# Attention layer with self and cross stage: the reciprocal sums ahead of scaling, both flips in slot 2, the start reordered

## The chip, the cores and the metric

One core of one Trainium2 chip runs the whole kernel; the program uses one core only. The metric is the time of one execution in device microseconds (us), the median of several runs.

## The reference

A transformer layer on 32 sequences of 128 tokens, width 512, 16 heads of 32, in float32: self-attention, cross-attention to a context, and an MLP of inner width 2048, each behind a layer norm with learned scale and bias and each added to its input.

```
def attention(q, k, v, mask):
    scores = einsum('bhqd,bhkd->bhqk', q, k) / sqrt(32)
    scores = scores * mask - 10000.0 * (1.0 - mask)
    return einsum('bhqk,bhkd->bhqd', softmax(scores), v)

ln = layernorm(x, ln1_s, ln1_b)
q, k, v = split(ln @ w_qkv + b_qkv, 3)
x = x + attention(q, k, v, ltor_mask) @ w_ao + b_ao
q = layernorm(x, ln2_s, ln2_b) @ w_q + b_q
k, v = split(encoder @ w_kv + b_kv, 2)
x = x + attention(q, k, v, cross_mask) @ w_co + b_co
x = x + gelu(layernorm(x, ln3_s, ln3_b) @ w1 + b1) @ w2 + b2
```

## The kernel before

**Stages and groups.** The self stage, the cross stage and the MLP follow one another. The intermediate rows go through device memory. In the attention stages two sequences form a group: groups 0 to 15 are the self stage, 16 to 31 the cross stage, and they form one pipeline without a break between them. "32" and "33" (`leads(g)`) are the rows that the MLP reads first, normed ahead of time. `run` (L326) unrolls most groups and puts groups 2 to 9 and 18 to 25 in a hardware loop on each engine, where semaphore targets are worked out from a register.

**Slots.** A group has eight slots, n = 0 to 7. Slots 0 to 3 take the first sequence's four blocks of four heads, slots 4 to 7 the second's. Each engine has its own program, written out by hand as `slot(g, n, ...)`, and waits on semaphores where it needs another's result. Within an engine everything runs in the order written. For block n of a group:
- TensorE writes the scores of a sequence into four banks (L542), in slot 7 of the group before for the first sequence and in slot 3 for the second. Before that it waits for `masked`, since the banks are reused.
- VectorE scales them by the mask (`scale_scores`, L870), then adds the mask's other part and takes the row minimum of the negative in four pieces (`mask_scores`, L880).
- ScalarE takes the exponentials with their sums (L758) one slot later.
- VectorE inverts the sums (`invert_sums`, L889) two slots later, GpSimd multiplies (`normalise`, L1253), TensorE transposes the probabilities (L551), ScalarE copies them (L749), and TensorE weighs the values with them (L563) in slots 2 and 6.

Beside this, slots 4 to 7 make the next group's keys and queries (L572), slots 1 and 2 the values, and slots 0 and 3 the output product of the group before (L584). VectorE adds its residual in `output_row` (L897); `y_done` lets TensorE reuse the bank, among others for the queries of slot 4.

**Flips.** A normed row tile must be transposed before it is multiplied. TensorE transposes (`flip`, L647), ScalarE writes the high float16 half (L788), VectorE the low half (L904). Both sequences use one bank, so the second flip waits for the low half of the first (`xTl_done`). `flips` (L291) says in which slot each stands; the last argument tells whether it stands in the middle of the slot or at its end. In the self stage it is the middle of slots 2 and 3.

**Scales.** Float16 halves need scales that are powers of two, found from the largest weights and inputs on the chip. `scale_norm` (L1030) reduces the norm rows and scales them in place. `input_scales` (L1140) calls it and derives further scales; it stands in slot 3 of groups 14 and 30, behind the low half of the second flip and ahead of slot 4. Each of its small steps waits for the one before. `look_self` (L1042) finds the largest weight of the self stage's units.

**Start.** SyncE issues the loads in the order x, norm rows (each vector broadcast to 128 partitions), the keys' weights, biases, the other weights. VectorE takes statistics, scales the norm rows, norms both rows, and looks at the keys' weights after that.

The order of slot 0 to 7 on VectorE around the masks is this:

```
if n % KC == 0 and (cur if n >= 2 else prev): invert_sums(*lag(g, n, 2))
if cur: scale_scores(g, n)
if n == 1 and prev: ...wait scaled...; invert_sums(*lag(g, n, 2))
if n in (1, 4) and prev: output_row(g - 1, n // 4)
if n % KC and ...: ...wait scaled...; invert_sums(*lag(g, n, 2))
if cur: mask_scores(g, n)
```

Of the kernel before, what the change touches and what calls it, by code (L numbers as in the profile page):

```python
# [60 lines left out]
def xattn_layer(nc, a, out):  # L61
# [11 lines left out]
    KC = H // P  # L73
# [10 lines left out]
    with ExitStack() as top:  # L84
# [147 lines left out]
        def attention(st):  # L232
# [58 lines left out]
            def flips(g, n, nxt, last):  # L291

                if not nxt:
                    inside = {(gN - 1, 4): (gN, 0), (gN - 1, 5): (gN, 1), (gN, 0): (gN + 1, 0), (gN, 1): (gN + 1, 1)}
                    return [("x", *inside[g, n])] if not last and (g, n) in inside else []
                if not crosses(g + 1):
                    return [("x", g + 1, n - 2)] if not last and n in (2, 3) else []
                if opens(g + 1):
                    return [("enc" if last else "x", g + 1, n - 2)] if n in (2, 3) else []
                if last:  # L300
                    return [("enc", g + 1, 0)] if n == 2 else []
                return {0: [("x", g + 1, 0)], 2: [("x", g + 1, 1)], 3: [("enc", g + 1, 1)]}.get(n, [])
# [104 lines left out]
            with nc.Block() as block:  # L407
                @block.sync
                def _(sp):
# [104 lines left out]

                    for b in range(GB):
                        load_x(0, b)
                    load_norm(sp, SELF)
                    for c in range(KC):
                        load_raw(sp, WK, c)
                    load_params(sp, SELF)  # L520
                    for u in (WQ, WV):
                        for c in range(KC):
# [341 lines left out]
                def _(dve):  # L864
# [85 lines left out]
                    def slot(g, n, cur, prev, nxt):  # L950

                        ahead = norms_ahead(g)
                        if n == 2 and opens(g):
                            add_row(int(crosses(g)))
                        if n % KC == 0 and (cur if n >= 2 else prev):
                            invert_sums(*lag(g, n, 2))
                        if cur:
                            scale_scores(g, n)
                        if n == 1 and prev:
                            if cur:  # L960
                                dve.wait_ge(s["scaled"], at(slot_no(g, n)))
                            invert_sums(*lag(g, n, 2))
                        if n in (1, 4) and prev:
                            output_row(g - 1, n // 4)

                        if n % KC == 0 and cur and known(g, 1):
                            dve.wait_ge(s["scaled"], at(slot_no(g, n)))
                            dve.sem_inc(s["mask_begun"], 1)
                        if n % KC and (cur if n >= 2 else prev and n != 1):
                            if cur:  # L970
                                dve.wait_ge(s["scaled"], at(slot_no(g, n)))
                            invert_sums(*lag(g, n, 2))
                        if cur:
                            mask_scores(g, n)
                        if n == 2 and prev:
                            low_context(g - 1, 1)
                        if n == 6 and cur:
                            low_context(g, 0)
                        for what, k, b in flips(g, n, nxt, False):
                            (flip_x if what == "x" else flip_enc)(k, b)  # L980
                        if cur or prev or n < 4:
                            split_weights(g, n)
                        for what, k, b in flips(g, n, nxt, True):
                            (flip_x if what == "x" else flip_enc)(k, b)
                        if not (cur or prev) and n >= 4:
                            split_weights(g, n)
                        if (g, n) == (0, 0):
                            statistics(1, 0)
                            for k in (0, 1, 4, 5, 6, 7):
                                norm_part(1, k)  # L990
                        elif (g, n) == (0, 2):
                            statistics(2, 0)
                            norm_part(2, 0)
                        elif (g, n) == (0, 3):
                            norm_part(2, 1)
                        elif ahead and g != -1 and (g, n) != (0, 1):
                            norm_part(g + 2, n)
                        if n == 7 and g != -1 and norms_ahead(g + 1):
                            statistics(g + 3, 0)
# [140 lines left out]
                    def input_scales(st):  # L1140


                        scale_norm(st)
                        if st == CROSS:
                            k = W_AT[CROSS] + WQ
                            step(nc.vector.tensor_tensor(back[:, CROSS, BQ:BQ + 1], power[:, k:k + 1],
                                                         power[:, SX + 1:SX + 2], ALU.mult))
                        else:
                            step(nc.vector.tensor_tensor(big[:, SG:SG + 1], power[:, SX + 2:SX + 3],
                                                         power[:, W_AT[UP]:W_AT[UP] + 1], ALU.mult))  # L1150
                            step(nc.vector.scalar_tensor_tensor(out=big[:, SG:SG + 1], in0=big[:, SG:SG + 1],
                                                                scalar=4.0 * TOP * TOP * ROOT, in1=big[:, SB1:SB1 + 1],
                                                                op0=ALU.mult, op1=ALU.add))
                            powers(SG, SG + 1)
                            step(nc.vector.tensor_tensor(back[:, UP, 0:1], power[:, W_AT[UP]:W_AT[UP] + 1],
                                                         power[:, SX + 2:SX + 3], ALU.mult))
                            step(nc.vector.tensor_tensor(back[:, UP, 1:2], power[:, W_AT[DOWN]:W_AT[DOWN] + 1],
                                                         power[:, SG:SG + 1], ALU.mult))
                        dve.sem_inc(scales_ready, 1)
# [21 lines left out]
                    def split_weights(g, n):  # L1181
# [18 lines left out]
                        if (g, n) in ((NG - 6, 5), (gN - 6, 5)):  # L1200
                            scales(CROSS if g < NG else UP)
                        if (g, n) in ((NG - 2, 3), (gN - 2, 3)):
                            input_scales(CROSS if g < NG else UP)

                    for b in range(GB):
                        statistics(0, b)
                    for b in range(GB):
                        dve.wait_ge(s["stats_done"], b + 1)
                        moments(0, b)
                    scale_norm(SELF)  # L1210
                    for b in range(GB):
                        centre(0, b)
                    for b in range(GB):
                        norm(0, b)
                    look_self((WK,), 0)
                    dve.wait_ge(s_const, CONSTANTS)
                    run(dve, slot)

# [423 lines left out]
```

## Time and profile before

| What | us |
|---|---|
| median of 3 runs | 1778.62 |
| lowest and highest run | 1777.15, 1781.05 |
| profiled execution, its time | 1779.09 |
| its span | 1777.3 |
| TensorE busy in the span | 1689.2 (95%) |
| VectorE, ScalarE busy | 1033.2 (58%), 1036.9 (58%) |
| GpSimd busy | 658.8 (37%) |

The span is the stretch from the first to the last instruction of the program in one execution. A timeline row gives the start in us from the start of the span, the duration, the engine and line of the kernel, the operation with the tiles it writes and reads, and in square brackets how long the engine idled before it and what ended that idle time. PE is TensorE, PEld its weight load, DVE VectorE, ACT ScalarE, POOL GpSimd, SPq SyncE's queue. Neighbouring matmuls overlap, so the start of the next is the better measure of what a group of them costs.

### The profile page before, as it was taken

The numbers are of one execution on the slowest core, as the hardware profiler recorded it, in microseconds if no ns is written. First come the engines' busy times: TensorE is split into PE (matmuls) and PEld (weight loads), VectorE is DVE, ScalarE is ACT, GpSimd is POOL, SyncE is SP. The second block draws the span as 40 slices with busy tenths as digits, with TensorE's granted clock in tenths as the row PEclk, the third lists the DMA queues.
The fourth block names the chain that finished last, engine by engine and source line by source line (L and its number), as shares of the span: only waits on it lengthen the run. The fifth ranks groups of instructions, "written<-read, shape, count | busy, mean of one in ns | idle before, by whom it ended". The sixth has DMA issues, their size and how long they took to land. (4 is left out here: it accounts for less than half of the span.)

```text
span 1777.3 us, 40192 instructions
## 1 busy us (share of the span) xinstructions
PE 1689.2 (95%) x13342; PEld 1032.7 (58%) x13342; DVE 1033.2 (58%) x3584; ACT 1036.9 (58%) x3138; POOL 658.8 (37%) x812
## 2 busy tenths in 40 slices
PE   3899999999999999999999997999999999999999
PEld 2567676766766766767667663444444444444444
DVE  6877777777776677777777764623233332324221
ACT  3677777778877777777788865532323232323332
POOL 0456556565654554655555642202020201010110
PEclk9999999999999999999999999999999999999999
DMA  5332223222231232332222312310101020202010
GB/s 157 98 103 92 89 86 100 86 64 88 92 102 52 82 111 92 112 100 97 91 94 99 116 40 94 96 60 13 59 12 65 6 66 5 71 0 71 0 48 24
DMA packets 83236, 130.31 MB, mean 73 GB/s; under 512 B 14144, under 2 KB 22336, under 8 KB 83136
## 3 DMA queue, kind: packets, MB, share of 16 engines
q1 hardware_dynamic: 83136, 129.04, 22.6%
q8 instruction: 55, 0.90, 0.2%
q14 instruction: 45, 0.37, 0.1%
HBM read 103.83 MB, written 25.17 MB: 73 GB/s over the span
## 5 line engine op out<-in xcount | busy, mean ns | idle before, releaser
L1253 POOL TENSOR_TENSOR a_p_s<-a_p_s,a_rcp 128x512 f32<-128x512 f32 x256 | 266.6, 1041 | 444.5 <-DVE a_rcp L889 444.4
L758 ACT ACTIVATE a_p_s<-a_t_s,a_mx 128x128 f32<-128x128 f32 x1024 | 398.7, 396 | 10.0 <-DVE a_mx L880 10.0
L1437 PE MATMUL m_ps_y<-w,m_g_r 128*128 128x512 f16 x1536 | 353.2, 379 | 0.0
L1423 PE MATMUL m_ps_h<-mlp_xT,w 128*128 128x512 f16 x1536 | 349.8, 379 | 2.0 <-PEq L407 1.7
L1522 DVE SCALAR_TENSOR_TENSOR m_g_r<-m_g_t,up_by,m_g_r 128x512 f16<-128x512 f32 x128 | 103.3, 807 | 407.0 <-ACT m_g_r L1495 406.6
L1423 PEld LDWEIGHTS m_ps_h<-mlp_xT,w 128*128 128x128 f16 x1536 | 150.0, 98 | 182.3 <-issue 2.2
L1437 PEld LDWEIGHTS m_ps_y<-w,m_g_r 128*128 128x128 f16 x1536 | 150.2, 98 | 176.6 <-DVE m_g_r L1522 0.2
L880 DVE CUSTOM_DVE_ANT_0 a_t_s<-a_ps_s,a_m_add 128x128 f32<-128x128 f32 x1024 | 231.3, 282 | 6.2 <-DVE a_ps_s L870 6.1
L1478 ACT ACTIVATE m_g_t<-m_ps_h,bias_cols,back 128x512 f32<-128x512 f32 x128 | 99.4, 776 | 222.6 <-PE m_ps_h L1423 222.6
L870 DVE TENSOR_TENSOR a_ps_s<-a_ps_s,a_m_mul 128x512 f32<-128x512 f32 x256 | 176.2, 688 | 52.3 <-PE a_ps_s L542 51.9
L749 ACT COPY a_pT<-a_ps_t 128x512 f32<-128x512 f32 x256 | 149.0, 582 | 93.9 <-PE a_ps_t L551 93.8
L1495 ACT ACTIVATE m_g_r<-m_g_t,up_by 128x512 f16<-128x512 f32 x128 | 92.4, 722 | 188.1 <-PE m_ps_y L1437 186.3
L572 PE MATMUL a_ps_q<-a_xT,w 128*128 128x256 f16 x1536 | 191.1, 275 | 9.2 <-DVE a_y_t L897 6.1
L758 ACT ACTIVATION_READ_ACCUMULATOR a_p_s<-a_t_s,a_mx 128x1 f32 x1024 | 197.6, 193 | 0.0
L584 PE MATMUL a_ps_q<-w,a_cT 128*128 128x512 f16 x768 | 185.0, 381 | 5.7 <-ACT a_v_t L781 4.2
L1591 POOL TENSOR_TENSOR m_rstd<-m_mv,eps_t 128x1 f32<-128x1 f32 x28 | 5.4, 191 | 491.0 <-DVE m_mv L1539 491.0
L572 PEld LDWEIGHTS a_ps_q<-a_xT,w 128*128 128x128 f16 x1536 | 146.2, 98 | 40.7 <-DVE a_y_t L897 17.2
L551 PE MATMUL a_ps_t<-ident,a_p_s 128*128 128x128 f32 x1024 | 157.8, 277 | 11.8 <-POOL a_p_s L1253 11.8
L551 PEld LDWEIGHTS a_ps_t<-ident,a_p_s 128*128 128x128 f32 x1024 | 122.2, 142 | 48.4 <-POOL a_p_s L1253 27.5
L584 PEld LDWEIGHTS a_ps_q<-w,a_cT 128*128 128x128 f16 x768 | 71.1, 98 | 79.8 <-issue 4.9
L772 ACT ACTIVATE qk<-a_ps_q,bias_cols,back 128x256 f32<-128x256 f32 x128 | 72.2, 564 | 59.1 <-PE a_ps_q L572 58.1
L572 PE MATMUL a_ps_c<-a_xT,w 128*128 128x256 f16 x768 | 95.7, 275 | 6.7 <-DVE w L1191 4.8
(118 smaller groups left out, 2264.5 us busy)
## 6 DMA issues: line engine op xcount, KB each, us to landing
w_stage<-in_w SPq DMA_DIRECT2D x64, 256.0 KB, 3.3
a_x_t<-in_x SPq DMA_DIRECT2D x32, 256.0 KB, 2.6
a_res_t<-in_x SPq DMA_DIRECT2D x32, 256.0 KB, 3.1
x_after_self<-a_y_t SPq DMA_DIRECT2D x32, 256.0 KB, 2.0
w_stage<-in_ctx SPq DMA_DIRECT2D x32, 256.0 KB, 3.1
a_x_t<-x_after_self SPq DMA_DIRECT2D x32, 256.0 KB, 2.7
a_enc_t<-in_ctx SPq DMA_DIRECT2D x32, 256.0 KB, 3.5
a_res_t<-x_after_self SPq DMA_DIRECT2D x32, 256.0 KB, 2.9
```

The source lines that it names most:

```text
L551: last = nc.tensor.transpose(ps_t[:, j], p_s[:, n % 2, j], ident[:])
L572: last = nc.tensor.matmul((ps_c if unit == WK else ps_q)[:, 0:GB], weights(g, hw)[:, unit, kc, c * P:(c + 1) * P], xt[:, hx, kc], start=(k ...
L584: last = nc.tensor.matmul(bank, lhs(hx, kc), weights(g, hw)[:, unit, kc], start=(k == 0), stop=(k == 2 * n - 1))
L749: nc.scalar.copy(pT[:, n % KC], ps_t[:]).then_inc(s["pT_copied"], 1)
L758: last = nc.scalar.activation(p_s[:, n % 2, j], t_s[:, n % 2, j], ACT.Exp, scale=-1.0, bias=mx[:, n % 2, j:j + 1], accum_out=sums[:, n % 2 ...
L870: nc.vector.tensor_tensor(ps_s[:, :, c], ps_s[:, :, c], m_mul[:, b].unsqueeze(1).to_broadcast([P, HQ, P]), ALU.mult).then_inc(s["scaled"], 1)
L880: last = nc.vector.tensor_tensor_reduce(out=t_s[:, n % 2, j], in0=ps_s[:, j, c], in1=m_add[:, b], scale=-1.0, scalar=LEAST, op0=ALU.add, o ...
L1253: nc.gpsimd.tensor_tensor(p_s[:, n % 2], p_s[:, n % 2], rcp[:, n % 2].unsqueeze(2).to_broadcast([P, HQ, P]), ALU.mult).then_inc(s["normal" ...
L1423: last = nc.tensor.matmul(ps_h[j % 2][:], w1[hw][:, j // KC, kc, (j % KC) * P:(j % KC + 1) * P], xT[:, hx, kc], start=(k == 0), stop=(k == ...
L1437: last = nc.tensor.matmul(ps_y[b][:], g_r[:, j % 2, hg, b * P:(b + 1) * P], w2[hw][:, j // KC, j % KC], start=(j == 0 and x == 0), stop=(j ...
L1478: nc.scalar.activation(g_t[:, j % 2], ps_h[j % 2][:], ACT.Gelu_apprx_tanh, bias=bias_cols[:, UP, j:j + 1], scale=back[:, UP, 0:1]).then_in ...
L1522: nc.vector.scalar_tensor_tensor(out=g_r[:, j % 2, LO], in0=g_t[:, j % 2], scalar=up_by[:, SG:SG + 1], in1=g_r[:, j % 2, HI], op0=ALU.mult ...
```

## The change

- On VectorE the inversion of the sums stands ahead of the scaling in every slot (before: in slots 0 and 4). In slot 1 the output row follows it, also ahead of the scaling. The wait for the scaling, with the count of masks begun, stands ahead of the mask in every slot but those of group 0.
- In the self stage (and for group 0) both flips stand in slot 2, the second at the slot's end on TensorE, ScalarE and VectorE.
- `input_scales` no longer calls `scale_norm`: that stays in slot 3 of groups 14 and 30, the rest goes to slot 5.
- At the start the norm rows are loaded behind the keys' weights, and VectorE looks at these weights before it scales the norm rows.

```
                 if not crosses(g + 1):
-                    return [("x", g + 1, n - 2)] if not last and n in (2, 3) else []
+                    return [("x", g + 1, int(last))] if n == 2 else []
...
-                    load_norm(sp, SELF)
                     for c in range(KC):
                         load_raw(sp, WK, c)
+                    load_norm(sp, SELF)
                     load_params(sp, SELF)
...
                         if n == 2 and opens(g):
                             add_row(int(crosses(g)))
-                        if n % KC == 0 and (cur if n >= 2 else prev):
+                        if n != 1 and (cur if n >= 2 else prev):
                             invert_sums(*lag(g, n, 2))
+                        if n == 1 and prev:
+                            invert_sums(*lag(g, n, 2))
+                            output_row(g - 1, 0)
                         if cur:
                             scale_scores(g, n)
-                        if n == 1 and prev:
-                            if cur:
-                                dve.wait_ge(s["scaled"], at(slot_no(g, n)))
-                            invert_sums(*lag(g, n, 2))
-                        if n in (1, 4) and prev:
-                            output_row(g - 1, n // 4)
-
-                        if n % KC == 0 and cur and known(g, 1):
+                        if n == 4 and prev:
+                            output_row(g - 1, 1)
+
+                        if cur and known(g, 1):
                             dve.wait_ge(s["scaled"], at(slot_no(g, n)))
                             dve.sem_inc(s["mask_begun"], 1)
-                        if n % KC and (cur if n >= 2 else prev and n != 1):
-                            if cur:
-                                dve.wait_ge(s["scaled"], at(slot_no(g, n)))
-                            invert_sums(*lag(g, n, 2))
+                        if cur and n >= 2 and not known(g, 1):
+                            dve.wait_ge(s["scaled"], at(slot_no(g, n)))
                         if cur:
                             mask_scores(g, n)
...
                     def input_scales(st):
-                        scale_norm(st)
                         if st == CROSS:
...
                         if (g, n) in ((NG - 2, 3), (gN - 2, 3)):
+                            scale_norm(CROSS if g < NG else UP)
+                        if (g, n) in ((NG - 2, 5), (gN - 2, 5)):
                             input_scales(CROSS if g < NG else UP)
...
+                    look_self((WK,), 0)
                     scale_norm(SELF)
                     for b in range(GB):
                         centre(0, b)
                     for b in range(GB):
                         norm(0, b)
-                    look_self((WK,), 0)
```

## Rows read from the trace of the kernel before

**Rows 1.** The page's first part, busy time of each engine over the span.

```profile
PE 1689.2 (95%) x13342; PEld 1032.7 (58%) x13342; DVE 1033.2 (58%) x3584; ACT 1036.9 (58%) x3138; POOL 658.8 (37%) x812
```

**Rows 2.** Busy time by stretch: PE, PEld, DVE, ACT, POOL, granted clock, DMA.

```profile
200.00:300.00 100.00, 97.24 (x1028) 70.99 (x1024) 75.09 (x316) 78.03 (x279) 57.96 (x72) 1.00 0.28 88
1034.60:1040.50 5.90, 5.90 (x28) 4.44 (x29) 3.72 (x21) 2.69 (x10) 3.31 (x3) 0.50 0.39 135
1078.10:1081.40 3.30, 2.71 (x9) 1.55 (x10) 0.33 (x5) 1.56 (x6) 3.22 (x4) 0.50 0.00 0
1300.00:1400.00 100.00, 99.44 (x470) 46.01 (x468) 33.49 (x46) 30.63 (x42) 17.36 (x18) 1.00 0.09 31
```

**Rows 3.** Timeline of a self group in the loop, slots 2 and 3; last, another group.

```profile
341.31 0.68 DVE L904 TENSOR_TENSOR a_xT<-a_ps_c,a_xT 128x512 f16<-128x512 f32 x1
341.64 0.60 PE L551 MATMUL a_ps_t<-ident,a_p_s 128*128 128x128 f32 x4
...
342.48 1.47 PE L584 MATMUL a_ps_q<-w,a_cT 128*128 128x512 f16 x6 [0.24 <-ACT a_v_t L781]
...
343.79 0.60 PE L647 MATMUL a_ps_c<-ident,a_xn 128*128 128x128 f32 x4
...
345.04 0.69 DVE L904 TENSOR_TENSOR a_xT<-a_ps_c,a_xT 128x512 f16<-128x512 f32 x1 [1.42 <-ACT a_xT L788]
...
346.05 1.17 PE L542 MATMUL a_ps_s<-qk 32*128 32x128 f32 x32
...
437.13 1.45 PE L584 MATMUL a_ps_q<-w,a_cT 128*128 128x512 f16 x6 [0.33 <-ACT a_v_t L781]
```

**Rows 4.** Timeline of a cross group in the loop, slot 3.

```profile
864.17 0.69 DVE L870 TENSOR_TENSOR a_ps_s<-a_ps_s,a_m_mul 128x512 f32<-128x512 f32 x1
...
864.89 0.18 DVE L889 RECIPROCAL a_rcp<-a_sums 128x4 f32<-128x4 f32 x1
...
865.15 1.04 POOL L1253 TENSOR_TENSOR a_p_s<-a_p_s,a_rcp 128x512 f32<-128x512 f32 x1 [3.12 <-DVE a_rcp L889]
...
866.25 0.66 PE L551 MATMUL a_ps_t<-ident,a_p_s 128*128 128x128 f32 x4
```

**Rows 5.** Timeline of VectorE, slot 0: the mask directly behind the scaling.

```profile
332.52 0.29 DVE L880 CUSTOM_DVE_ANT_0 a_t_s<-a_ps_s,a_m_add 128x128 f32<-128x128 f32 x1 [0.20 <-DVE a_ps_s L870]
```

**Rows 6.** Timeline of group 0, slots 2 and 3.

```profile
62.45 1.27 DVE L922 BATCH_NORM_STATS2 a_stat<-a_x_t 128x6 f32<-128x512 f32 x2
...
65.71 0.66 PE L551 MATMUL a_ps_t<-ident,a_p_s 128*128 128x128 f32 x4 [1.59 <-POOL a_p_s L1253]
```

**Rows 7.** Timeline of TensorE in groups 10, 14 and 16.

```profile
389.10 0.66 PE L551 MATMUL a_ps_t<-ident,a_p_s 128*128 128x128 f32 x4 [0.50 <-POOL a_p_s L1253]
...
509.03 1.48 PE L572 MATMUL a_ps_q<-a_xT,w 128*128 128x256 f16 x12 [2.88 <-DVE a_y_t L897]
...
563.18 0.66 PE L551 MATMUL a_ps_t<-ident,a_p_s 128*128 128x128 f32 x4 [1.26 <-POOL a_p_s L1253]
```

**Rows 8.** Timeline of TensorE in group 31, slot 7.

```profile
1078.69 1.12 PE L551 MATMUL a_ps_t<-ident,a_p_s 128*128 128x128 f32 x4 [3.13 <-POOL a_p_s L1253]
```

**Rows 9.** Timeline of group 30, from the norm rows in slot 3 to slot 4.

```profile
1030.88 0.75 DVE L1039 TENSOR_SCALAR norm_row<-norm_row,up_by 128x1024 f32<-128x1024 f32 x1
...
1033.08 0.18 DVE L889 RECIPROCAL a_rcp<-a_sums 128x4 f32<-128x4 f32 x1 [0.23 <-DVE back L1157]
...
1034.59 2.74 PE L572 MATMUL a_ps_q<-a_xT,w 128*128 128x256 f16 x12 [3.25 <-DVE a_y_t L897]
```

**Rows 10.** Timeline of the start.

```profile
9.32 1.22 DVE L1035 TENSOR_REDUCE part<-norm_row 128x2 f32<-128x1024 f32 x1 [4.08 <-DMA norm_row<-in_ln_b]
...
15.07 2.28 DVE L1045 TENSOR_REDUCE most_self<-raw_wt 128x1 f32<-128x2048 f32 x1
...
15.81 1.28 ACT L788 ACT_TABLE_LOAD   x1 [15.81 <-PE a_ps_c L647]
```

**Rows 11.** DMA issues near 4.0 us: KB each, us from issue to landing.

```profile
raw_wt<-in_w_qkv SPq DMA_DIRECT2D x1, 256.0 KB, 7.9
```

## The prediction

> **What bounds the kernel now.** I read the engines' busy shares first, then the busy time by stretch, then every gap of TensorE in the timeline. TensorE is busy 95% of the span, the others 58% or less [rows 1]. In the self stage it is busy 97.24 of 100 us, in the MLP 99.44 [rows 2], and the change touches nothing in the MLP. So whatever an edit gives or takes must pass through one of TensorE's gaps in the attention stages, about 2.5 us in 100 plus some single ones; and as the stages follow one another, a gap that closes moves the end by as much. VectorE's own time is worth nothing unless TensorE is waiting for it.
>
> **The change, part by part.** The durations are one execution's, and all sums are against the profiled execution, 1779.09 us (span 1777.3 and 1.8 around it); the median of the runs is 0.47 lower.
>
> *Second flip at the end of slot 2 (groups 0 to 14).* It issues no DMA; its place in the queues of TensorE, ScalarE and VectorE is what moves. Now: the transposes of slot 2 start at 341.64. In 343.79 to 344.23 a flip costs TensorE 0.44, and the transposes of the same shape the same, so the output product could start at 342.08; it starts at 342.48, held by ScalarE's copy of the values: 0.40 lost [rows 3]. The second flip now fills that hole. It may start when the first one's low half is out of the bank: VectorE's row ends 341.31+0.68 = 341.99 [rows 3], in time by 0.09. But VectorE and ScalarE run in order, so what stood in front of this flip now stands behind it. From flip to the start of its low half took 345.04-343.79 = 1.25 [rows 3]; so the low half starts near 343.36 (342.08 and 1.28, ScalarE being fuller there), the next instruction 0.61 later, 343.97. That is the inversion, GpSimd follows 0.26 after its start and takes 1.04 [rows 4], and the transposes start 0.06 behind that, 345.32. The scaling starts at 344.06, and its mask 0.90 later (0.70 and 0.20), since with nothing between them the wait on the scaling (now in every slot, with its count of masks begun) costs 0.20 [rows 5]; four mask pieces of 0.21 and 0.08 end about 345.88, and the scores start at 345.94. They start at 346.05 now [rows 3]. So of 0.40 only 0.11 is won; TensorE's bare order would have had them at 345.6. Outside the loops, where the idle before that product reads 0.33 for 0.24 (342.48, 437.13) [rows 3], I take 0.19. Groups 2 to 9 are in the loop; 1 and 10 to 14 are not. Together 8 x 0.11 + 6 x 0.19 = 2.0 us won. Ends: 15 x 0.40 = 6 won if VectorE keeps up, 2 lost if the chain is 0.24 longer in each.
>
> The Trainium skill (VectorE: DVE Perf Modes, The DRAIN you can't avoid) says that a semaphore after each operation costs nothing, as the next one waits for the pipe anyhow. The rows say otherwise: 0.90 from scaling to mask with the wait, against 0.61 between neighbours without one [rows 3, 5]. By the rule the scores would come at about 345.7 and the self groups would win some 4 us in place of 2.
>
> *Group 0 pays for it.* There is no output product to fill, and VectorE has two statistics (1.27) behind the flips of slot 2 [rows 6]. They ran at 62.45, before the second flip; now they wait for it. It follows slot 2's transposes near 62.9, as today; its low half starts 1.25 and, its transposes being slow at half rate, about 0.45 later, at 64.6, the statistics run 65.2 to 66.5, the inversion 66.4, GpSimd to 67.7, and the transposes start near 67.75 in place of 65.71 [rows 6]: 2.0 lost (ends 0 and 2.2). TensorE then idles about 3.8 us, and the clock may fall behind it: a gap of 3.25 was followed by 5.9 us at half rate (granted 0.50, the 1.2 GHz level) [rows 2]. I add 1.2 (0 to 1.7).
>
> *Inverted sums first.* In slots 2, 3, 5, 6 and 7 the inversion started 864.89-864.17 = 0.72 after the scaling [rows 4]. It now starts ahead of it, so GpSimd and the transposes can be 0.72 earlier; scaling and mask come 0.09 plus 0.08 later. That pays only where the transposes wait:
> - cross groups in the loop: the transposes of slot 3 start at 866.25 just after GpSimd (865.15+1.04) [rows 4]; TensorE could have had them at 866.10. With 0.05 that their cold start costs, 0.20 x 8 groups = 1.6 won. The mask then ends at 866.05, still in time.
> - group 10, where the scales sit in slot 5: the transposes at 389.10 idle 0.50 behind GpSimd [rows 7]. The 0.72 covers that, but slot 7 is late as well and passes on 0.57, which I take.
> - group 16, slot 1: transposes idle 1.26 behind GpSimd [rows 7], 0.71 won.
> - group 31, which is bound by VectorE: the inversion of slot 5 comes 0.73 sooner, through it the context and all of slot 7; there the next one comes 0.73 sooner again. The idle of 3.13 before 1078.69 [rows 8] shrinks, 1.46 won.
> Inverting first could make VectorE wait for the exponentials ahead of the scaling. In the loops they end before VectorE gets there in every slot; in slot 6 of the groups without staged weights they end late, and there VectorE is idle afterwards. I take 0; if that cover failed, up to 0.7 in four groups. In the two places where no inversion precedes the mask now (slots 0 and 4) the order is the old one.
>
> *Output row ahead of scaling in slot 1.* The product ends as VectorE gets there; scaling comes some 0.1 later, covered by ScalarE, which is still at the values when the mask ends. The store behind the output row is issued 0.8 sooner and the bank comes free sooner, and nobody waits for either. 0; at worst 0.1 in each of 30 groups.
>
> *Norm scaling and input scales apart.* In slot 3 of groups 14 and 30 this chain stands before an output row, and TensorE idles 2.88 and 3.25 us for it [rows 7, 9]. The long part (reduce and rescaling of the norm rows) stays in slot 3. What leaves is, at the end of the cross stage, from 1030.88+0.66 = 1031.54 to 1033.08: 1.54 won [rows 9]; at the end of the self stage one small step and its wait, 0.38. In slot 5 the moved steps (about 1.4) stand behind the mask, with the inversion of slot 6 queued behind them; that waits for exponentials anyhow. 0, at worst 0.5.
> Behind the 3.25 us gap TensorE ran at half rate: 12 matmuls took 2.74 against 1.48 behind the gap of 2.88 [rows 7, 9]. The stretch to 1040.5 holds 3.0 us of full-rate work in 5.9 [rows 2]. The gap falls to 1.7, well under the 2.88 that did no harm, so 2.9 won. Behind the gap of 3.13 the clock was 0.50 as well [rows 2]; it falls to 1.7 too, but other gaps are near: 0.7 (0 to 1.4).
>
> *Start: keys' weights looked at first.* VectorE idles 4.08 until the norm rows are in at 9.32; the look at the keys' weights takes 2.28 at 15.07 [rows 10]. It looks like 2.28 to win. But it is hidden now: ScalarE loads its table from 15.81 for 1.28 and then flips for 0.6, and only then, at 17.7, can VectorE go on [rows 10]; the look ended at 17.35. What does move is the norm rows' arrival: on SyncE's queue their two DMAs now stand behind the four of the weights. The last of these, issued near 4.0, landed 7.9 later, about 11.9 [rows 11]; by then the same eight transfers (two x tiles, two norm rows, four weights) were all in. In the new order the last of the eight is a norm row. Bounds: 11.9 (2.6 lost), and 10.0 if the small bias DMAs issued next do not delay it (0.7 lost). I take 11.2: 1.9 lost. The look, some 7 to 9.3, fits before it. The delay passes whole through norm, flips, second look and first scores, one chain without slack.
>
> **The sum.** Lost: 1.9 + 2.0 + 1.2 = 5.1. Won: 2.0 + 1.6 + 0.57 + 0.71 + 1.46 + 1.54 + 0.38 + 2.9 + 0.7 = 11.9. Net 6.8 won: 1772.3 on the profiled execution, 1771.8 on the median; I say 1772.
>
> **Rivals.**
> - *The clock does not come back* (or falls elsewhere, at the gap of 2.5 left in group 14): 3.6 of the gain goes, 1775.5. For it: all gaps stay over 1.5 us. Against: a gap of 2.88 left the rate whole. Chance 0.2.
> - *The chain of the moved flip decides the self groups.* TensorE to ScalarE to VectorE, then inversion and mask, is 3.86 us for 3.97 that are free. If the first flip's low half misses its 0.09, or ScalarE's copy of the values delays the second, each of 15 groups loses. From 0.45 a group the kernel is slower than before, and at 0.75 it stands at 1772 + 11.2 = 1783. For it: the thin margin. Against: every link is a measured row. Chance 0.09.
> - *TensorE's order decides*: VectorE keeps up, 0.40 a group in 15 groups, group 0 costs little: 4 to 5 more, 1767.5. Chance 0.16.
> - *The inversion is not what the transposes wait for* (the change does not do what it says): the 1.6, 0.57, 0.71 and 1.46 fall away, 1776.3. Against: GpSimd's end is 0.06 before each start. Chance 0.05.
> - The forecast has 0.5.
>
> The forecast's own range is 1769 to 1775. With the clock case and the bare-order case the range is 1766.5 to 1777.5. A change of 0.2% (3.6 us) is about what a measurement tells from none. Faster than 1775.1: 0.44 of the forecast, 0.16, 0.07 of the clock case, 0.67. Slower than 1782.2: most of the flip rival and a little of the start, 0.08. The rest 0.25.
>
> **What would show it.** The scaling of the norm rows starts at 11 to 12 us (under 10: the start loses nothing). In group 0 the statistics stand behind the second flip and the next transposes idle over 3 us. The time from one looped self group to the next falls by 0.11 (by 0.4: bare order; it grows: the flip rival), in cross groups by 0.20. The gap near 1034 is 1.7 and its matmuls take 1.48 per 12. The self gap near 509 is 2.5. Wrong would be a start delay with no return in group 30, or self groups longer than now.

## The result, and the profile after

The changed kernel takes 1775.55 us in the median of 12 runs (1772.44 to 1777.40), the kernel before, run beside it, 1778.72 (1776.42 to 1783.72): a ratio of 0.9977, 95% interval 0.9967 to 0.9986. It is faster, by 3.2 us and not by the 6.8 of the forecast. The profiled execution took 1773.55 (span 1771.7), so it is one of the shorter ones, 2.0 under its median; a second set of 8 runs (below) has the median 1774.87 beside 1779.83, ratio 0.9969 (0.9959 to 0.9980).

TensorE's busy time fell by 2.3 us against [rows 1], the span by 5.6. The rest of the gain is idle time.

```profile
PE 1686.9 (95%) x13342; PEld 1035.0 (58%) x13342; DVE 1036.9 (59%) x3584; ACT 1036.4 (58%) x3138; POOL 658.0 (37%) x812
```

The same view by stretch as [rows 2] (PE, PEld, DVE, ACT, POOL, granted clock, DMA): the looped self groups, the stretch around the start of slot 3 in group 0, the first microseconds of slot 4 of groups 14 and 30, then group 31.

```profile
200.00:300.00 100.00, 98.31 (x1023) 71.29 (x1022) 77.63 (x322) 78.31 (x281) 58.89 (x71) 1.00 0.29 90
67.20:74.00 6.80, 5.35 (x47) 4.12 (x48) 4.61 (x25) 2.43 (x11) 3.48 (x6) 0.50 0.13 41
510.90:514.30 3.40, 3.32 (x16) 2.64 (x17) 3.14 (x20) 0.54 (x1) 1.70 (x2) 0.51 0.44 126
1033.10:1039.00 5.90, 5.90 (x55) 5.37 (x56) 5.29 (x28) 4.37 (x16) 3.54 (x4) 1.00 0.43 133
1067.30:1077.50 10.20, 7.27 (x51) 4.42 (x40) 5.31 (x24) 6.86 (x29) 9.10 (x9) 0.50 0.00 0
```

The half rate behind group 30's gap is gone (granted 1.00). But it stands in three other stretches: behind the long gap of group 0, behind group 14's gap, and over more of group 31.

Slots 2 and 3 of a looped self group, which answer to [rows 3]. The second flip is where it should be (346.42), the product follows it without idle time (346.88), and the transposes start 0.05 behind GpSimd's end (348.55+1.04). From the transposes of slot 2 to the scores it is 350.24-345.92 = 4.32 us; it was 4.41.

```profile
345.58 0.68 DVE L904 TENSOR_TENSOR a_xT<-a_ps_c,a_xT 128x512 f16<-128x512 f32 x1
345.92 0.60 PE L551 MATMUL a_ps_t<-ident,a_p_s 128*128 128x128 f32 x4
...
346.42 0.63 PE L647 MATMUL a_ps_c<-ident,a_xn 128*128 128x128 f32 x4
346.88 2.75 PE L584 MATMUL a_ps_q<-w,a_cT 128*128 128x512 f16 x12
...
347.70 0.69 DVE L904 TENSOR_TENSOR a_xT<-a_ps_c,a_xT 128x512 f16<-128x512 f32 x1 [1.43 <-ACT a_xT L788]
...
348.30 0.17 DVE L889 RECIPROCAL a_rcp<-a_sums 128x4 f32<-128x4 f32 x1
...
348.39 0.67 DVE L870 TENSOR_TENSOR a_ps_s<-a_ps_s,a_m_mul 128x512 f32<-128x512 f32 x1
...
348.55 1.04 POOL L1251 TENSOR_TENSOR a_p_s<-a_p_s,a_rcp 128x512 f32<-128x512 f32 x1 [3.68 <-DVE a_rcp L889]
...
349.64 0.65 PE L551 MATMUL a_ps_t<-ident,a_p_s 128*128 128x128 f32 x4
...
350.10 0.08 DVE L880 DVE_READ_ACCUMULATOR2_ANT a_mx<- 128x1 f32 x1
...
350.24 0.95 PE L542 MATMUL a_ps_s<-qk 32*128 32x128 f32 x24
```

Slot 3 of a looped cross group, for [rows 4]. GpSimd's part of the chain now ends at 864.54+1.04 = 865.58, and the transposes follow the product without a wait.

```profile
864.29 0.17 DVE L889 RECIPROCAL a_rcp<-a_sums 128x4 f32<-128x4 f32 x1
...
864.54 1.04 POOL L1251 TENSOR_TENSOR a_p_s<-a_p_s,a_rcp 128x512 f32<-128x512 f32 x1 [3.27 <-DVE a_rcp L889]
...
866.22 0.60 PE L551 MATMUL a_ps_t<-ident,a_p_s 128*128 128x128 f32 x4
```

Group 0, for [rows 6]: flip, low half, both statistics, and only then the inversion, GpSimd and the transposes, which idled 1.59 us before and idle 3.79 now.

```profile
64.26 0.60 PE L647 MATMUL a_ps_c<-ident,a_xn 128*128 128x128 f32 x4
...
66.12 1.28 DVE L922 BATCH_NORM_STATS2 a_stat<-a_x_t 128x6 f32<-128x512 f32 x2
...
67.31 0.16 DVE L889 RECIPROCAL a_rcp<-a_sums 128x4 f32<-128x4 f32 x1
67.39 0.68 DVE L870 TENSOR_TENSOR a_ps_s<-a_ps_s,a_m_mul 128x512 f32<-128x512 f32 x1
68.10 0.29 DVE L880 CUSTOM_DVE_ANT_0 a_t_s<-a_ps_s,a_m_add 128x128 f32<-128x128 f32 x1
...
68.65 1.12 PE L551 MATMUL a_ps_t<-ident,a_p_s 128*128 128x128 f32 x4 [3.79 <-POOL a_p_s L1251]
```

TensorE's single gaps in groups 14, 16 and 30, for [rows 7, 9]: 2.50 for 2.88, 0.21 for 1.26, 1.81 for 3.25. Group 10's gap of 0.50 is gone altogether.

```profile
510.98 2.74 PE L572 MATMUL a_ps_q<-a_xT,w 128*128 128x256 f16 x12 [2.50 <-DVE a_y_t L897]
...
565.71 0.66 PE L551 MATMUL a_ps_t<-ident,a_p_s 128*128 128x128 f32 x4 [0.21 <-POOL a_p_s L1251]
...
1033.08 1.16 PE L572 MATMUL a_ps_q<-a_xT,w 128*128 128x256 f16 x9 [1.81 <-DVE a_y_t L897]
```

Group 31, for [rows 8]. The gap of 3.13 is 1.87, but in the slot before it the one of 0.37 has become 1.06. There the inversion was done at 1067.65, and GpSimd did not take it up until 1068.69, as it was still at a norm. (In the kernel before it was the same there: an inversion done at 1072.62 was taken up at 1073.81.)

```profile
1067.45 1.28 POOL L1236 TENSOR_TENSOR a_xn<-a_xn,norm_row 128x512 f32<-128x512 f32 x1
1067.48 0.17 DVE L889 RECIPROCAL a_rcp<-a_sums 128x4 f32<-128x4 f32 x1
...
1068.69 1.04 POOL L1251 TENSOR_TENSOR a_p_s<-a_p_s,a_rcp 128x512 f32<-128x512 f32 x1
...
1069.78 1.11 PE L551 MATMUL a_ps_t<-ident,a_p_s 128*128 128x128 f32 x4 [1.06 <-POOL a_p_s L1251]
...
1072.76 1.11 PE L551 MATMUL a_ps_t<-ident,a_p_s 128*128 128x128 f32 x4 [1.87 <-POOL a_p_s L1251]
```

The start, for [rows 10]. Nothing waits for the norm rows: their reduction starts as the look ends, at 9.95 in place of 9.32.

```profile
7.63 2.29 DVE L1042 TENSOR_REDUCE most_self<-raw_wt 128x1 f32<-128x2048 f32 x1 [2.60 <-DMA raw_wt<-in_w_qkv]
9.95 1.22 DVE L1032 TENSOR_REDUCE part<-norm_row 128x2 f32<-128x1024 f32 x1
```

Measured from the first scores of one group to those of the next (within one profile the looped groups of a kind repeat within 0.02 us, but for group 2, which takes 0.09 longer in two of the kernels; so such a length is sharp), the kernels of the study stand so. The columns are us; the first is the first scores of all, the last from group 31's first scores to the MLP.

| Kernel | start | group 0 | looped self | 14 | 16 | looped cross | 30 | 31 | median |
|---|---|---|---|---|---|---|---|---|---|
| before | 46.74 | 34.63 | 31.11 | 34.26 | 36.12 | 32.43 | 38.12 | 42.77 | 1778.7 |
| before, again | 45.65 | 37.30 | 31.11 | 35.93 | 36.13 | 32.43 | 35.24 | 43.65 | 1779.7 |
| changed | 47.33 | 39.28 | 31.02 | 35.35 | 34.93 | 32.14 | 33.95 | 42.09 | 1775.6 |
| changed, again | 48.97 | 39.17 | 31.02 | 33.75 | 34.92 | 32.14 | 33.98 | 42.24 | 1774.9 |
| flip of group 0 back | 47.84 | 34.27 | 31.02 | 33.72 | 34.92 | 32.14 | 33.95 | 42.29 | 1769.8 |
| all flips back | 47.04 | 34.17 | 31.11 | 35.50 | 34.92 | 32.14 | 33.96 | 42.43 | 1770.9 |
| low half late | 48.19 | 34.76 | 30.78 | 35.39 | 34.92 | 32.14 | 33.94 | 42.60 | 1768.0 |
| four edits | 47.73 | 33.74 | 30.78 | 32.52 | 34.93 | 32.14 | 33.39 | 42.02 | 1761.0 |

### The profile page after: what moved, and what is told of

It reads as the page before. It is cut to its first block and busy times, and to the rows that moved or that the text cites. A ratio compares the mean times of both kernels' runs of the same rounds, so it can differ in the third digit from the quotient of the medians.

```text
span 1771.7 us, 40378 instructions
## 1 busy us (share of the span) xinstructions
PE 1686.9 (95%) x13342; PEld 1035.0 (58%) x13342; DVE 1036.9 (59%) x3584; ACT 1036.4 (58%) x3138; POOL 658.0 (37%) x812
## 5 line engine op out<-in xcount | busy, mean ns | idle before, releaser
L880 DVE CUSTOM_DVE_ANT_0 a_t_s<-a_ps_s,a_m_add 128x128 f32<-128x128 f32 x1024 | 237.0, 287 | 42.1 <-DVE a_ps_s L870 41.5
```

Of the source, the lines that this page charges most:

```text
L880: last = nc.vector.tensor_tensor_reduce(out=t_s[:, n % 2, j], in0=ps_s[:, j, c], in1=m_add[:, b], scale=-1.0, scalar=LEAST, op0=ALU.add, o ...
```

## The experiments

The kernel before ran beside each set. Its medians there were 1779.48, 1779.83 and 1779.17.

**The flip of group 0.** Only group 0's second flip goes back:

```
+ if opens(g):
+     return [("x", g + 1, n - 2)] if not last and n in (2, 3) else []
  return [("x", g + 1, int(last))] if n == 2 else []
```

> The changed kernel, but in group 0 alone the second flip stands in the middle of slot 3, as before. Theory (the flip of group 0 costs, since VectorE's two statistics and the next inversion stand behind it): the gap of 3.79 us before the transposes of slot 3 in group 0 shrinks to about 1, the stretch of half rate that begins at 67.2 in the changed kernel goes, group 0 takes 34.6 us in place of 39.28, and the time is 4.65 us under the changed kernel's 1775.5, near 1770.9. Rival 1 (the half rate has another cause than this gap): only the 2.8 us come back, 1772.7. Rival 2 (it is the inversions' new order that delays group 0): nothing comes back, 1775.5.

It took 1769.82 us (ratio 0.9948, 0.9935 to 0.9962), 5.7 under the changed kernel's first median. The statistics stand ahead of the flip again, and the idle time of 3.79 is 0.70, less than the 1.59 of before, since the inversion is now first in the slot. No half rate follows.

```profile
63.56 1.28 DVE L924 BATCH_NORM_STATS2 a_stat<-a_x_t 128x6 f32<-128x512 f32 x2
...
64.75 0.16 DVE L891 RECIPROCAL a_rcp<-a_sums 128x4 f32<-128x4 f32 x1
...
66.08 0.66 PE L553 MATMUL a_ps_t<-ident,a_p_s 128*128 128x128 f32 x4 [0.70 <-POOL a_p_s L1253]
```

So one flip in one group cost 5.0 us there (39.28-34.27), more than all the other moved flips win. Both rivals fall; the median is 1.1 under the theory's 1770.9.

**The low half apart from its flip.** The flip and ScalarE's high half stay at the end of slot 2; VectorE's low half moves behind slot 3's inversion and scaling:

```
  scale_scores(g, n)
+ if n == 3 and cur and nxt and not crosses(g + 1):
+     flip_x(g + 1, 1)
  ...
  for what, k, b in flips(g, n, nxt, True):
-     (flip_x if what == "x" else flip_enc)(k, b)
+     if not (cur and not crosses(g + 1)):
+         (flip_x if what == "x" else flip_enc)(k, b)
```

> The changed kernel, but in groups 0 to 14 VectorE does the low half of the second flip in slot 3, behind slot 3's inversion and scaling and ahead of its mask; the flip itself and its high half stay at the end of slot 2. Theory (in the changed kernel slot 3's inversion and scaling queue behind the low half, which waits 1.4 us for ScalarE): inversion and scaling run in that idle time, the transposes of slot 3 follow the product without the 0.16 and 0.07 they lose now, and the wait from scaling to mask is covered; 0.23 in each of 15 groups, 3.4 us, and group 0 gets its statistics early again, 4.65: near 1767.5, with 30.8 from one looped self group to the next in place of 31.02. Rival 1 (the mask, now behind the low half, is as late as before and sets the scores): only group 0 is better, 1770.9, looped groups 31.02. Rival 2 (the statistics are not what delays group 0): 1772.1.

It took 1768.04 (0.9941, 0.9927 to 0.9954). The looped self groups are 30.78 apart, as the theory has it. Slot 3 of one:

```profile
340.36 0.60 PE L551 MATMUL a_ps_t<-ident,a_p_s 128*128 128x128 f32 x4
340.62 0.17 DVE L889 RECIPROCAL a_rcp<-a_sums 128x4 f32<-128x4 f32 x1
340.71 0.67 DVE L870 TENSOR_TENSOR a_ps_s<-a_ps_s,a_m_mul 128x512 f32<-128x512 f32 x1
...
342.13 0.69 DVE L904 TENSOR_TENSOR a_xT<-a_ps_c,a_xT 128x512 f16<-128x512 f32 x1 [0.75 <-ACT a_xT L788]
342.74 0.28 DVE L880 CUSTOM_DVE_ANT_0 a_t_s<-a_ps_s,a_m_add 128x128 f32<-128x128 f32 x1
...
343.91 0.60 PE L551 MATMUL a_ps_t<-ident,a_p_s 128*128 128x128 f32 x4
344.44 1.17 PE L542 MATMUL a_ps_s<-qk 32*128 32x128 f32 x32
```

Inversion and scaling now run while VectorE used to idle for ScalarE, and the low half stands between scaling and mask, so that the wait between these two no longer costs idle time. The scores start 0.53 behind the transposes, for 0.60 (349.64 to 350.24) in the changed kernel. From the transposes of slot 2 to the scores it is 4.08. That is TensorE's bare order, 0.33 a group under before, where the forecast's third rival had 0.40.

**All flips back.** `flips` returns the old list for groups 0 to 14; the inversions stay first.

> The changed kernel with all the flips of groups 0 to 14 in their old places; everything else of the change stays. Theory (the moved flip wins 0.09 to 0.17 in 14 groups and loses 4.65 in group 0): 1775.5 + 1.7 - 4.65 = 1772.6, looped self groups 31.11 apart. Rival (the moved flip is worth its place, and the small gain is lost elsewhere): above 1776.

It took 1770.93 (0.9953, 0.9939 to 0.9966), below the theory's 1772.6, as group 0 came to 34.17, better than the 34.63 that were put in. So the moved flip of the change, by itself, made the kernel slower.

**The old start**, that is norm rows loaded ahead of the weights and the look behind the norm:

```
+ load_norm(sp, SELF)
  for c in range(KC):
      load_raw(sp, WK, c)
- load_norm(sp, SELF)
  ...
- look_self((WK,), 0)
  scale_norm(SELF)
  ... (centre, norm)
+ look_self((WK,), 0)
```

> The changed kernel with the start of the kernel before: norm rows loaded ahead of the keys' weights, weights looked at behind the norm of the first rows. Theory (the look of 2.28 us in front of the norm's scaling delays the first chain, the transfers land as early in either order): the first scores start 0.6 us earlier, 46.7 in place of 47.33, and the time is 0.6 less, 1774.9. Rival (the start's length is set by the weights): the first scores start at 47.3 or later, 1775.5 or more.

It took 1772.53 (0.9961, 0.9947 to 0.9974), with the first scores at 46.84. The median is 2 to 3 us under the changed kernel's, more than the start explains; the first scores, and not the time, are what bears the theory out, and they scatter (below). Group 0 took 37.56 in this profile, 1.7 less than in the changed kernel's, with the same gap of 3.79 but 3.4 us less of half rate; so more than the start differs between the two.

**The changed kernel again.**

> The changed kernel once more, as the base of its neighbours on the same chip and to see which stretches at half rate come again. Theory (the half rate in group 0 belongs to the idle time there, the one in group 14 comes and goes): half rate behind the first flips of group 0 again, groups 2 to 9 at 31.02 and 18 to 25 at 32.14 as before, the time 1775.5 within 2. Rival (all stretches at half rate are fixed by the code): also the 3.4 us of half rate in group 14 and 10.2 near 1067 to 1078, as in the first profile.

It took 1774.87. Group 0 has its 3.79 us of idle time again, and half rate behind it, 3.4 us of it this time. Group 14 took 33.75 in place of 35.35, at full rate behind the same gap of 2.5, and group 31 had 6.8 us at half rate where the first profile had 10.2. The rival falls: of the three stretches only those of group 0 and group 31 came again, and with other lengths.

**The inversions back**, with the moved flip kept:

```
- if n != 1 and (cur if n >= 2 else prev):
+ if n % KC == 0 and (cur if n >= 2 else prev):
      invert_sums(*lag(g, n, 2))
  ...
+ if n % KC and (cur if n >= 2 else prev and n != 1):
+     if cur: dve.wait_ge(s["scaled"], at(slot_no(g, n)))
+     invert_sums(*lag(g, n, 2))
  mask_scores(g, n)
```

> The changed kernel with the inversions and the output rows of VectorE in their old places; the moved flip stays. Theory (a cross group gives 0.29 because the transposes wait for GpSimd, and in slot 3 of a self group the inversion now stands behind the low half, so there it matters even more): looped cross groups 32.43 in place of 32.14, group 16 1.2 longer, group 10 0.9 longer, and each self group 0.6 longer (the inversion 0.72 later, of which 0.1 is slack), 31.6 in the loop: 1775.5 + 2.6 + 1.2 + 0.9 + 9 = 1789, slower than before. Rival (the order of inversion and scaling only shifts work of VectorE that nobody waits for): 1775.5 to 1777.

It took 1790.90 us, slower than before: 1.0058 (1.0044 to 1.0072). Cross groups are 32.42 apart and group 16 takes 36.10, as before; self groups 31.74. Slot 3 of one:

```profile
356.61 0.69 DVE L870 TENSOR_TENSOR a_ps_s<-a_ps_s,a_m_mul 128x512 f32<-128x512 f32 x1
357.34 0.18 DVE L889 RECIPROCAL a_rcp<-a_sums 128x4 f32<-128x4 f32 x1
...
358.69 0.66 PE L551 MATMUL a_ps_t<-ident,a_p_s 128*128 128x128 f32 x4 [0.75 <-POOL a_p_s L1254]
```

With the old order of inversion the moved flip costs 0.63 a looped self group; with the inversion first it wins 0.09. This is the forecast's flip rival as it would have come: 11 us over before.

**The input scales back in slot 3** (`NG - 2, 5` and `gN - 2, 5` become `3`).

> The changed kernel with the input scales computed in slot 3 behind the scaling of the norm rows, as before. Theory (they stand before the output row of slot 4): the gap in group 30 goes from 1.81 back to 3.2 and the half rate behind it comes back, group 30 38.0 in place of 33.95, group 14 0.4 longer: 1775.5 + 4.5 = 1780. Rival (the half rate near 1034 in the kernel before had another cause): group 30 takes 35.4, 1777.3.

It took 1776.22 in the median of 11 runs (0.9981, 0.9973 to 0.9990): 1.35 over the changed kernel beside it, not 4.5. The two intervals overlap, so the time alone hardly tells them apart; group 30 alone is 1.6 longer. The gap is back and is the longest seen in group 30, yet the rate behind it is whole:

```profile
1032.78 1.48 PE L572 MATMUL a_ps_q<-a_xT,w 128*128 128x256 f16 x12 [3.41 <-DVE a_y_t L897]
...
1032.80:1038.70 5.90, 5.90 (x55) 5.38 (x56) 4.63 (x28) 4.38 (x16) 4.22 (x4) 1.00 0.42 133
```

Group 30 took 35.57. The theory is wrong, the rival's 35.4 near.

**The norm rows scaled in slot 4** (`NG - 2, 3` and `gN - 2, 3` of `scale_norm` become `4`).

> The changed kernel with the scaling of the norm rows one slot later in groups 14 and 30, behind the mask of slot 4 and so behind its output row. Theory (TensorE's gap of 2.51 and 1.81 us there is the wait for that output row): the gap goes, about 1.3 us of it come back ahead of the transposes of slot 5, whose inversion now stands behind it, and group 14 keeps its rate: group 14 32.7 in place of 35.35, group 30 33.2 in place of 33.95, 1775.5 - 3.4 = 1772. Rival (the wait only moves to slot 5): group 14 and 30 as before within 0.3, 1775.5.

It took 1772.06 (0.9952, 0.9938 to 0.9966). The gap before the output row's successor is gone, 1.26 come back ahead of slot 5's transposes, and group 14 takes 32.79, as the theory has it. The wait moves, at half its size. In group 30 1.27 of 1.81 come back, and 33.71 is only 0.24 better, where the theory had 0.75. Of the 2.6 us that group 14 gained on the first profile, 1.6 are half rate that fell there in that profile and not in the second (33.75).

```profile
511.77 0.75 DVE L1036 TENSOR_SCALAR norm_row<-norm_row,up_by 128x1024 f32<-128x1024 f32 x1
...
513.33 0.17 DVE L889 RECIPROCAL a_rcp<-a_sums 128x4 f32<-128x4 f32 x1
...
514.67 0.66 PE L551 MATMUL a_ps_t<-ident,a_p_s 128*128 128x128 f32 x4 [1.26 <-POOL a_p_s L1251]
```

**Four edits together.** Flip of group 0 back, low half late in groups 1 to 14, norm rows in slot 4, old start.

> Four edits on the changed kernel together: low half of the second flip in slot 3 ahead of the mask (groups 1 to 14), group 0's second flip back in slot 3, scaling of the norm rows behind the mask of slot 4, and the old start. Theory (each works on a wait of its own, so the gains add): 0.24 in 14 groups, 4.7 in group 0, 2.7 in groups 14 and 30, 0.8 at the start, 11.6 under the changed kernel: 1763.3 by the chip on which that one took 1774.9, ratio to before 0.991. Looped self groups 30.78, group 0 34.3, group 14 32.5. Rival (the gains overlap, or half rate falls on other gaps): above 1766.

It took 1761.04 us (1759.77 to 1765.16), ratio 0.9903 (0.9888 to 0.9917): 18 us under the kernel before and the fastest of the study. The pieces add up, and the total is 2.3 better than expected. The looped groups and group 14 are where their own experiments had put them (table); group 0 is 0.5 shorter than with its flip alone put back and group 30 0.3 shorter than with the norm rows alone moved, for reasons that were not looked into. The start gave nothing in this profile: 47.73.

**The kernel before again.**

> The kernel before once more, to see which stretches at half rate belong to it. Theory (the half rate behind the gap of 3.25 us in group 30 comes and goes, as a gap of 3.41 there was once followed by none): the gap is there again, group 30 takes 35.3 without half rate behind it or up to 38.1 with it; the half rate near 61 to 64 and near 1071 to 1081 comes again. Rival (it is fixed by the code): group 30 takes 38.1 again. Time 1779 within 2.

It took 1779.71. The gap of 3.25 in group 30 is there to the hundredth, and behind it TensorE ran at full rate:

```profile
64.62 0.69 PE L551 MATMUL a_ps_t<-ident,a_p_s 128*128 128x128 f32 x2 [2.92 <-POOL a_p_s L1253]
...
1038.07 1.48 PE L572 MATMUL a_ps_q<-a_xT,w 128*128 128x256 f16 x12 [3.25 <-DVE a_y_t L897]
...
1038.10:1044.00 5.90, 5.90 (x55) 5.37 (x56) 4.64 (x29) 4.40 (x16) 3.50 (x4) 1.00 0.41 135
63.60:70.30 6.70, 5.68 (x49) 4.38 (x50) 4.52 (x24) 2.44 (x10) 3.40 (x6) 0.50 0.24 74
510.70:514.10 3.40, 3.40 (x17) 2.66 (x18) 3.04 (x19) 0.56 (x1) 1.06 (x2) 0.50 0.40 130
```

Group 30 took 35.24 in place of 38.12, while group 14, at full rate in the first profile, now had half rate behind its gap, and group 0 twice as much of it as before. There the gap before the transposes of slot 3 was 2.92 for the 1.59 of [rows 6], with the same code.

**Only the look back**, the loads in their new order.

> The changed kernel with the look at the keys' weights behind the norm of the first rows, as before; the norm rows stay loaded behind the weights. Theory (it is the look of 2.28 us, not the order of the loads, that delays the first scaling): the norm's scaling begins at 9.1 in place of 9.95 and the first scores at 46.6 to 46.9 in place of 47.3, time 0.6 to 0.8 less than the changed kernel. Rival (the norm rows arrive later behind the weights, as the prediction had it): the norm's scaling begins at 10 to 11.9, time as the changed kernel or more.

It took 1774.12 in 7 runs (0.9966, 0.9955 to 0.9978), which is not told apart from the 1774.87 of the changed kernel. The trace says more. The norm rows, loaded behind the weights, are in at 9.51 and the first scores at 46.95:

```profile
9.51 1.22 DVE L1032 TENSOR_REDUCE part<-norm_row 128x2 f32<-128x1024 f32 x1 [4.43 <-DMA norm_row<-in_ln_b]
```

With the norm rows loaded first, that reduction began at 8.20, 9.32, 9.42 and 10.28 in four executions; with the look in front, at 9.66 to 10.81 in eight (mean 10.29 against 9.31). The means of the first scores are 47.81 and 46.74, from single values of 47.04 to 48.97 and 45.65 to 47.73; they overlap, so the difference of 1.1 is known to about 1 us only.

## Why the forecast was right in direction, and its gain too large

The median came 3.6 us over the forecast of 1772. That is 0.6 outside the forecast's own range of 1769 to 1775 and inside the wider one of 1766.5 to 1777.5, which takes in two of the rivals. Taken step by step, with the sizes of the table:

- **Self groups: the chain held.** Relative to the transposes of slot 2, the prediction had the second low half 1.72 us later, the inversion 2.33, the transposes 3.68 and the scores 4.30. Measured: 1.78, 2.38, 3.72 and 4.32. In the loop 0.09 a group was won for 0.11; groups 11 to 13 won 0.17 each for 0.19, group 1 0.36. The mask ends at 350.18 and the scores start 0.06 behind it, so it is the mask that sets the end, as the sum assumed. But it sets it by 0.07 only: TensorE could have had the scores 0.53 behind its transposes (343.91 to 344.44 in the low-half kernel), at 350.17, had the mask ended sooner. The prediction's price without the wait, scores at about 345.7, left that out: with its own transposes at 345.32 they could not come before 345.85. The wait's 0.19 also has two parts. From scaling to mask it is 0.71 in group 0 (67.39 to 68.10), where the wait stands alone, and 0.86 in the other groups, where the count of masks begun stands behind it, against 0.60 between neighbours without either (347.70 to 348.30). By the rule of the Trainium skill (VectorE: DVE Perf Modes, The DRAIN you can't avoid) a semaphore after each operation costs nothing. The trace disagrees with it by 0.1 for the wait alone and by 0.26 with the count. The low-half kernel takes the chain away and wins the 0.24 that were missing: 0.07 of it is this, the rest is the transposes, which no longer wait for GpSimd.
- **Group 0: right mechanism, underrated.** The idle time before the transposes was forecast at 3.8 and is 3.79, 2.2 more than before, for a term of 2.0; half rate followed, for which the prediction put in 1.2. Beside the first profile of the kernel before that loses 4.65 for 3.2; beside its second, where the gap was 2.92 with half rate behind it, the second profile of the changed kernel loses 1.87. What the moved flip costs in group 0 thus depends on where the rate falls. Beside the kernel with the inversions first and the old flip it loses 5.0, as that one idles only 0.70: the prediction didn't credit group 0 with the inversions.
- **Inversions first: more than forecast.** A looped cross group gives 0.29 for 0.20. Of this 0.20 is slot 3, as worked out. The other 0.09 is slot 1, where from the first of the products ahead of the transposes to the one behind them it is 3.02 us in place of 3.11; the inversion is first there too, and the prediction did not work that slot out. Group 10 gave 1.21 for 0.57 and 0.19, group 16 gave 1.19 for 0.71.
- **Group 31: in part lost on GpSimd.** 0.68 won in one pair of profiles and 1.41 in the other, for 1.46 and 0.7 of clock. The inversion of slot 6 did come early, but GpSimd had a norm of 1.28 us in hand and took the inversion up 1.04 us after it was ready; the step looked at VectorE's order and not at the queue of the engine that takes over, although the trace of the kernel before shows a like wait of 1.2 us there. The two pairs differ by where the half rate fell as well, so this one does not explain all of the missing gain.
- **Scales apart: idle time as forecast.** The gap in group 30 fell by 1.44 for 1.54, the one of group 14 by 0.38 for 0.38. With the scales back group 30 was 1.6 longer. The output row ahead of the scaling in slot 1 shows no cost, as every looped group got shorter; no run moved it by itself.
- **Start: right sign, wrong reason.** The prediction let the norm rows arrive at 11.2. They were in before the look ended, for they were issued at 3.5 and 4.0 and took 4.5 and 5.0 us to land. What delays the chain is the look itself, which the prediction took to fit in ahead of them: it can't begin before the weights are in, 7.3 to 8.5. The cost is 1.1 in the mean of the first scores, known to about 1 us, for 1.9.
- **The step that failed is the clock.** "So 2.9 won" behind group 30, and 0.7 behind group 31, took what one execution showed as a property of the kernel. With the "I add 1.2" of group 0 the clock stands in the sum at +2.4. The kernel before, run again, had the same gap at full rate, and so had the changed kernel with the input scales back and a gap of 3.41. In their two profiles each, before and changed kernel had the same 17 and 24 us of half rate between the first scores and the MLP; only its place changed.

Without the clock the forecast's terms come to 2.0+1.6+0.57+0.71+1.46+1.54+0.38-1.9-2.0 = 4.4 us won. The measured lengths, with profiles at full rate compared wherever there are two, give: looped self 0.7, groups 1 and 11 to 13 0.9, group 10 1.2, group 14 0.5, cross groups 17 to 26 2.6, group 16 1.2, group 30 1.3, group 31 1.0 (the mean of both pairs, which have half rate in it), less 1.1 for the start and, from its idle time, 2.2 for group 0: 6.1 won. The medians differ by 3.2 and 5.0 in the two sets. The 1 to 3 us between are of the size of the half rate that now stands behind group 0's gap in every profile, and in one of two before; that they are this and nothing else was not measured. So two errors met and partly cancelled: steps rated 1.7 too low, and a clock rated at +2.4 net that in truth seems to take something away.

Of the rivals, the clock case ("does not come back, or falls elsewhere", 1775.5) has the measured time to the tenth. That is in part luck: its number rests on the same steps, rated 1.7 too low. Of its reason one half holds: the rate fell in group 14 behind the gap of 2.5 in the first profile. Behind group 30's gap it did come back, in both profiles of the changed kernel, but the kernel before had it there too in one of its two. TensorE's bare order did not come, but can be had with the low half moved; the flip rival and the useless inversion fall with the self and the cross groups.

## What to carry to other kernels

Before crediting an edit with half-rate time that it removes, profile the same kernel twice: one profile shows where the rate fell in that execution, not what the kernel costs. When work is moved past a queue, price the first and the last round of a loop by themselves; here one group of fifteen, with two statistics in it that the others don't have, gave back more than the others won. Where an engine idles in front of a low half, a scaling or an inversion that is ready belongs into that hole: here splitting the flip from its low half brought the time 2.9 us under that with all flips back, where moving both together had put it 4 to 5 us over.

## What the hardware showed that was not expected

The rate behind a gap of TensorE is not fixed by the gap. Behind the gap of slot 4 in group 30 it fell in one of two profiles at 3.25 us and not at 3.41; behind the 1.9 to 2.9 us of group 14 it fell in 6 of 11 profiles. In group 0 it went with the idle time before the transposes of slot 3. Behind the 3.79 us there (4.52 with the inversions back) 3.4 or 6.8 us of half rate came in all seven profiles of kernels with the flip moved and its low half in front of the statistics; behind 0.70 to 1.26 us none came in four profiles; the kernel before had none behind 1.59 and 6.8 behind 2.92. In the kernel before the gap in turn depends on the rate: with the same code it was 1.59 where the rate had been half just before it (3.4 us from 60.9), and 2.92 where TensorE had worked at full rate up to it.

What stands between two instructions of VectorE counts by the piece. From scaling to mask it was 0.71 to 0.74 us with one wait, 0.84 with two waits (slot 4 of group 0 in the changed kernel), and 0.85 to 0.90 with a wait and the count. The count, an instruction by itself, thus costs VectorE about 0.15 wherever nothing covers it. A kernel without it was not run.
